# Two PSUM banks for the output sums of the third stage, and the router's logits in the ring banks

### Which function is being tuned?

```python
value = (norm_kv @ W_dv).reshape(B, S, NH, VD)
out = jnp.einsum('bhqk,bhkd->bhqd', attn, value)
x = x + out.transpose(0, 2, 1, 3).reshape(b, sq, NH * VD) @ W_o
...
h = _rmsnorm(_layernorm(x), rms_weight)      # LayerNorm ahead of the block, RMSNorm in it
logits = ht @ router_w
sh = jax.nn.silu(ht @ sw_gate) * (ht @ sw_up) @ sw_down
```

### Which lines change?

The output sums get two banks, `lv_out0` and `lv_out1`, used by the parity of the tile. The bank `lv_lg` is gone: the logits are now computed in `ring[3]`, and their transposes are written to `ring[0]`. The waits follow: the output products wait for the add of the tile before the last, the fourth gate/up product for the copy of the logits, the transposes for the first silu, and the first down product for the copy of the transposed logits.

```diff
@@ -1311,8 +1311,9 @@
 
     ring = [pb(f"lv_ring{i}", [P, H], F32) for i in range(4)]
     pv_ps = [pb(f"lv_pv{i}", [P, H], F32) for i in range(2)]
-    out_ps = pb("lv_out", [P, H], F32)
-    lg_ps = pb("lv_lg", [P, H], F32)
+    out_ps = [pb(f"lv_out{i}", [P, H], F32) for i in range(2)]
+    lg_ps = ring[2 * FC - 1]
+    lgT_ps = ring[0]
 
     names = """const_in wo_in1 wr_in wgu_in wd_in x1_in p_in0 p_in1 n_in0 n_in1 h_out base_out zeroed
         wvo_mm wvo_hi wvo_lo w_hi w_lo n_hi n_lo pv_mm o_hi o_lo out_mm x2 moments copied stats hn hT_mm hT_hi
@@ -1595,7 +1596,7 @@
                 dve.wait_ge(s["hn"], g * TG + t + 1)
                 dve.wait_ge(s["copied"], g * TG + t + 1)
                 dve.wait_ge(s["out_mm"], g * TG + t + 1)
-                nc.vector.tensor_tensor(x2[:, t, :], out_ps[:, :], xres[:, t, :], ALU.add).then_inc(s["x2"], 1)
+                nc.vector.tensor_tensor(x2[:, t, :], out_ps[t % 2][:, :], xres[:, t, :], ALU.add).then_inc(s["x2"], 1)
 
             def moments(g, t):
                 dve.wait_ge(s["x2"], g * TG + t + 1)
@@ -1648,7 +1649,7 @@
             def router(g):
                 dve.wait_ge(s["lgT_mm"], g + 1)
                 dst = logits[:, g * TG:(g + 1) * TG, :] if isinstance(g, int) else logits[:, bass.ds(g * TG, TG), :]
-                nc.vector.tensor_copy(dst, lg_ps[:, 0:TG * E].rearrange("p (t e) -> p t e", t=TG)).then_inc(s["logits"], 1)
+                nc.vector.tensor_copy(dst, lgT_ps[:, 0:TG * E].rearrange("p (t e) -> p t e", t=TG)).then_inc(s["logits"], 1)
 
             def base(g, t):
                 if t == 0:
@@ -1744,11 +1745,11 @@
                 n = g * TG + t
                 if q == 0:
                     pe.wait_ge(s["o_lo"], n * BT + BT)
-                    if not (first(g) and t == 0):
-
-                        pe.wait_ge(s["x2"], n)
+                    if not (first(g) and t < 2):
+
+                        pe.wait_ge(s["x2"], n - 1)
                 for i in range(q * HP, (q + 1) * HP):
-                    last = product(nc, out_ps[:, :], both(oT, every, t % 2, i, every), both(wvo, every, i, every),
+                    last = product(nc, out_ps[t % 2][:, :], both(oT, every, t % 2, i, every), both(wvo, every, i, every),
                                    i == 0, i == NH - 1)
                 if q == BT - 1:
                     last.then_inc(s["out_mm"], 1)
@@ -1764,13 +1765,14 @@
 
             def router(g):
                 pe.wait_ge(s["hT_lo"], g * TG + TG)
-
-                pe.wait_ge(s["logits"], g + 1)
                 for c in range(HC):
                     last = product(nc, lg_ps[:, :], router_weights(wr, c), both(hT, every, c, every), c == 0, c == HC - 1)
                 last.then_inc(s["lg_mm"], 1)
 
             def shared_up(g, m):
+                if m == 2 * FC - 1:
+
+                    pe.wait_ge(s["lg_sb"], g + 1)
                 for c in range(HC):
                     last = product(nc, ring[m][:, :], both(wgu, every, c, slice(m * P, (m + 1) * P)),
                                    both(hT, every, c, every), c == 0, c == HC - 1)
@@ -1778,13 +1780,17 @@
 
             def logit_transposes(g):
                 pe.wait_ge(s["lg_sb"], g + 1)
+                pe.wait_ge(s["silu"], g * FC + 1)
                 settle(pe, s["settled_pe"])
                 for t in range(TG):
-                    last = nc.tensor.transpose(lg_ps[:, t * E:(t + 1) * E], lgT[:, t * P:(t + 1) * P], ident[0:E, 0:E])
+                    last = nc.tensor.transpose(lgT_ps[:, t * E:(t + 1) * E], lgT[:, t * P:(t + 1) * P], ident[0:E, 0:E])
                 last.then_inc(s["lgT_mm"], 1)
 
             def shared_down(g, t):
                 pe.wait_ge(s["a_lo"], g * FC + FC)
+                if t == 0:
+
+                    pe.wait_ge(s["logits"], g + 2)
                 for m in range(FC):
                     last = product(nc, ring[t][:, :], both(aT, every, m, slice(t * P, (t + 1) * P)),
                                    both(wd, every, m, every), m == 0, m == FC - 1)
```

### What does the profiler show before the change?

How to read it: one execution, slowest core, us unless ns; L and a number is a source line. 1 busy time by engine, 2 the same in 40 slices (tenths; PEclk the granted TensorE clock), 3 DMA queues, 4 the chain that set the end, 5 groups by cost and what they waited for, 6 DMA issues and landing times. The chain is left out here.

```text
span 2076.5 us, 33633 instructions
## 1 busy us (share of the span) xinstructions
PE 1810.3 (87%) x11572; PEld 1390.1 (67%) x11573; DVE 1055.8 (51%) x2197; ACT 823.9 (40%) x1471; POOL 500.3 (24%) x432
## 2 busy tenths in 40 slices
PE   5999998599999999959999999999842798899885
PEld 4777775587777778727777777877632565566653
DVE  6776774447776666764444345344349422222221
ACT  5776674445545545342332232232134132222221
POOL 4222321023332233310000000000015244444443
PEclk9999999899999999979999999999976899999998
DMA  3221231401111111263343344144042244544443
GB/s 127 76 82 66 78 114 56 133 22 66 45 56 56 45 66 40 87 202 82 87 113 97 77 117 117 38 117 118 21 181 118 56 87 85 90 85 88 91 86 61
DMA packets 95422, 178.08 MB, mean 86 GB/s; under 512 B 8976, under 2 KB 28176, under 8 KB 92944
## 3 DMA queue, kind: packets, MB, share of 16 engines
q1 hardware_dynamic: 79248, 139.73, 21.0%
q0 software_dynamic: 16128, 37.76, 10.0%
HBM read 114.02 MB, written 63.44 MB: 85 GB/s over the span
## 5 line engine op out<-in xcount | busy, mean ns | idle before, releaser
L1588 DVE TENSOR_TENSOR lv_oT<-lv_pv,lv_oT 128x512 fp32r<-128x512 f32 x128 | 88.1, 690 | 267.3 <-ACT lv_oT L1478 264.5
L1478 ACT CAST lv_oT<-lv_pv 128x512 fp32r<-128x512 f32 x128 | 75.2, 588 | 355.2 <-PE lv_pv L1740 355.2
L113 PE MATMUL lv_out<-lv_wvo,lv_oT 128*128 128x512 f32 x512 | 205.7, 402 | 9.2 <-DVE lv_x L1598 8.6
L115 PE MATMUL lv_out<-lv_wvo,lv_oT 128*128 128x512 f32 x512 | 204.0, 399 | 0.0
L114 PE MATMUL lv_out<-lv_wvo,lv_oT 128*128 128x512 f32 x512 | 203.3, 397 | 0.0
L1440 POOL COPY front<-lv_x 128x512 f32<-128x512 f32 x32 | 18.6, 617 | 579.6 <-DMA out<-front 499.0
L1949 POOL DMA_INDIRECT out<-ex_y,ex_to_row x72 | 114.4, 1589 | 165.2 <-DMA out<-ex_y,ex_to_row 123.4
L2227 PE MATMUL ex_y_ps<-ex_wd,ex_aT 128*128 x288 | 141.0, 613 | 9.0 <-issue 8.4
L2153 DVE TENSOR_TENSOR ex_gated<-ex_gu_ps,ex_gated 128x256 f32<-128x256 f32 x72 | 30.6, 425 | 203.9 <-ACT ex_gated L2010 203.9
L113 PE MATMUL ex_gu_ps<-ex_wgu,ex_hT 128*128 x288 | 120.7, 419 | 3.5 <-DVE ex_hT L2148 2.1
L113 PEld LDWEIGHTS lv_out<-lv_wvo,lv_oT 128*128 128x128 f32 x512 | 97.9, 191 | 36.2 <-issue 15.2
(11 more groups left out here) (322 smaller groups left out, 4564.0 us busy)
## 6 DMA issues: line engine op xcount, KB each, us to landing
lv_probs<-probs SPq DMA_DIRECT2D x96, 256.0 KB, 3.9
probs<-ls_parts SPq DMA_DIRECT2D x64, 256.0 KB, 2.1
front<-in_x SPq DMA_DIRECT2D x8, 1024.0 KB, 5.2
xa_xres<-in_x SPq DMA_DIRECT2D x8, 1024.0 KB, 5.1
front<-x SPq DMA_DIRECT2D x8, 1024.0 KB, 5.7
lv_xres<-x SPq DMA_DIRECT2D x8, 1024.0 KB, 7.9
h<-front SPq DMA_DIRECT2D x8, 1024.0 KB, 4.3
ex_wgu<-in_ex_Wgu SPq DMA_DIRECT2D x8, 1024.0 KB, 14.9
```

Source lines behind the costliest of these rows:

```text
L113: nc.tensor.matmul(out, a[0], b[0], start=first, stop=False)
L115: return nc.tensor.matmul(out, a[1], b[0], start=False, stop=last)
L1478: nc.scalar.copy(oT[0][:, t % 2, :, b * S:(b + 1) * S], pv_ps[b % 2][:, :].rearrange("p (h q) -> p h q", h=NH)).then_inc(s["o_hi"], 1)
L1588: nc.vector.tensor_tensor(oT[1][part], pv_ps[b % 2][:, :].rearrange("p (h q) -> p h q", h=NH), oT[0][part].bitcast(F32), ALU.subtract).the ...
```

### How long did it take before?

| | |
|---|---|
| time, median of 3 | 2080.14 us (2078.71 to 2081.51) |
| the profiled execution: time, span | 2078.36 us, 2076.5 us |
| granted TensorE clock, mean | 0.955 |
| PE, DVE, ACT, POOL busy (share of the span) | 87%, 51%, 40%, 24% |
| output products (L113, L114, L115 into `lv_out`), first to last start | 931.3 to 1496.1 us |
| PE busy from 1195 to 1495 us | 291.44 us |

### What happened to the run time?

Change in run time: -0.96%.

| | before | after |
|---|---|---|
| time, median | 2079.43 us (2077.14 to 2081.51) | 2059.90 us (2059.59 to 2060.74) |
| profiled execution: time, span | 2078.36, 2076.5 us | 2060.74, 2059.0 us |
| first to last start of an output product | 931.4 to 1496.1: 564.7 us | 931.2 to 1476.7: 545.6 us |

The ratio is 0.9904 (95% interval 0.9892 to 0.9916): 19.5 us faster, where 12.5 had been forecast; the range had its lower end at 2064.5. Ahead of the first output product the two traces differ by 0.2 us. Between the first and the last output product they differ by 19.1 us: the gain lies there. (Behind it the profiled execution after is 1.9 us longer; it has two stretches of 3.4 us at half clock there, from 1492.9 and from 1510.0 us, that a second trace of the same kernel doesn't have.)

The account below looks back on a forecast made before the run. TensorE was taken to set the pace in the third stage. About 11.9 us for twelve gaps and 1 us for second pauses were given as 2080 - 12.5 = 2067.5 us, range 2064.5 to 2073.5.

Parts of the forecast that it names:

- turns that wait for the add alone: Third stage, first output product at a tile's turn: twelve gaps waiting for VectorE's add vanish, about 11.9 us.
- pause behind the pv product: Turns also waiting for the latents' split: output product starts 0.38 us late, about five times more, 1.9 at most, counted 1.
- this stays: Turns of the second kind: the wait for the latents' split ahead of the pv product (7 waits, 10.1 us) remains.
- The price of a turn: One wait for the add at a turn costs 0.90 + 0.09 = 0.99 us, though recorded as 0.74.
- TensorE would only arrive earlier at a wait that doesn't move: Main doubt, at the latents' split: only five gaps of the first group's period stay won, time about 2075 us.
- the new waits on the ring banks bind: Strongest way to no gain: these waits cost over 1.5 us in each of eight groups, 2080 or more, up to 2083.

### Why was the prediction right in its direction and too small?

The main cause of the measured outcome is the wait that the change takes away: TensorE's first output product of a tile no longer waits for VectorE's add out of the only bank of sums. With the banks as changed, but that wait put back at every tile, the kernel took 0.9990 of the time before (0.9980 to 1.0001), where the change takes 0.9904. The new banks, the logits in the ring and the moved waits neither gain nor cost anything that this shows.

The step of the prediction that failed is its sum: it priced the lost waits of the output products and put everything around them at nothing. It had no term for TensorE's clock, which gave 4.8 us, and it held the next wait, that for the split of the latents, to be fixed, which gave 1.7 us. Its 12.5 us were stated for terms that add up to 12.9, with no source for the difference.

A turn is the place where TensorE goes from the output products of one tile to those of the next, with the pv product (probabilities times latents) between them. At eleven turns it waited only behind the pv product, for the add. At six others it waited first ahead of the pv product, for VectorE's split of the latents, and then behind it. From the first to the last output product it is 564.7 us before and 545.6 after. The two traces have the same 2387 matmuls there in the same order, and comparing them start by start splits the 19.1 us up:

| part | forecast | from the two traces |
|---|---|---|
| turns that wait for the add alone, 11 of them | 11.9 us (12 counted) | 10.80 us |
| pause behind the pv product, at 6 turns | 1 us | 2.36 us |
| wait for the split of the latents, at 6 turns | 0 ("this stays") | 1.71 us |
| half clock behind 3 of the 6 turns | not seen | 4.75 us |
| beginning of the run, longer after | not seen | -0.44 us |
| rest | | -0.04 us |

**The price of a turn** was right: forecast at 0.99 us from a recorded wait of 0.74, it was 0.97 at nine of the eleven turns, 1.34 and 0.74 at the other two. The count was one too high: the twelfth recorded wait (0.31 us) was the second pause of a turn of the other kind, which the prediction's next term already held. With the wait put back at the first tile of seven groups alone, seven recorded waits of 0.74 us returned, and the run of output products grew by 8.2 us: 6.8 for them, most of the rest for a longer chain on VectorE.

**The pause behind the pv product** was sized too small. The prediction measured 0.38 us at one turn, took it five times, 1.9 us at most, and then counted 1 without a reason. Six turns had it, worth 0.34 to 0.37 us at five and 0.56 at one. With the wait put back at the second tile of seven groups, these six turns gave 2.4 us again.

**"This stays" was wrong.** The prediction took the wait for the split of the latents as fixed. It fell by 0.3 to 0.5 us at five of six turns and rose by 0.4 at the last. The chain on VectorE ahead of it starts from the sums of a pv product (in the traces of before and of after its first operation waits for ScalarE's copy of them), so it moved forward with TensorE; GpSimd's copy of the group moved with respect to it and slowed three of its small operations instead of four at those five turns, and four instead of three at the last (0.3 to 0.6 us each, mostly 0.5, instead of 0.16). At the turn looked at above all, from that first operation to the end of the split it took 9.26 us before and 8.85 after. With the wait at the first tile put back, four were slowed again at the five turns, three at the last, and the split's wait rose from 6.0 to 7.6 us in all. The Trainium skill, "SBUF — State Buffer", section "Who interferes with whom", says that a VectorE instruction with two SBUF inputs contends with a GpSimd instruction that reads SBUF. The traces agree for the slowed operations with two inputs (TENSOR_TENSOR, 0.51 to 0.53 us) and for the low part, which reads one of its two inputs from PSUM and kept 0.69 us; a TENSOR_SCALAR with a single input was slowed as well (0.54 before, 0.47 after).

**The clock was left out.** The largest missing term is 4.8 us: in the trace of before, three stretches of 3.4 us ran at a granted clock of 0.50, that is 1.2 GHz instead of 2.4, each shortly behind a turn in which TensorE had stood for 1.5 to 1.6 us ahead of the pv product and 0.4 us behind it. Each cost 1.6 us. Over windows of 70 us the granted clock of that trace reads 1.00 or 0.98, which looks like nothing; the windows of 0.98 are those in which the three stretches lie. Over all traces (pauses by the starts) it was:

| pauses at the turn | kernel | followed by half clock |
|---|---|---|
| 1.5 to 1.7 us, then 0.4 | before, two traces; changed, with the old wait at every tile | 3, 3 and 2 of 5 each: 8 of 15 |
| 0.9 to 1.2 us, then 0.6 | the sixth turn of the same three | 0 of 3 |
| 2.2 to 2.5 us alone | changed, with two more operations on VectorE | 2 of 6 |
| 1.5 to 1.6 us alone | changed, with the old wait at the first tile of the groups | 0 of 5 |
| 1.0 to 1.3 us, then 0.4 to 0.6 | changed, with the old wait at the second tile | 0 of 6 |
| 1.0 to 1.3 us alone | changed, two traces | 0 of 12 |

So the change, which takes the second pause away and shortens the first, took the half clock away as well; how much of that each of the two does is open, as five or six turns are few. The Trainium skill, "TensorE: Matmul & The Clock Gate", section "What's actually happening", describes two states, half rate when the engine has been idle and full rate when it has been busy; the two levels agree with these rows. Which of several equal pauses is followed by the lower level was not settled, and their length alone does not tell it: the two traces of the kernel before disagree on the fourth and the fifth turn.

**The doubts** of the prediction, that TensorE would only arrive earlier at a wait that doesn't move (2075 us), or that the new waits on the ring banks bind (up to 2083 us), both failed. The chain moved with TensorE; and with all these new waits in place and the old one back the time was 0.9990 of that of before, not longer.

With the clock and the moving wait in the sum the forecast would have been 12.9 + 1.7 + 4.8 = 19.4 us, against 19.5 measured. Part of that closeness is luck: 1.1 us too many for the turns stand against 1.4 too few for the pause behind the pv product, and two of the three traces with the old wait at every tile have three stretches at half clock, the third has two.

### What carries over to other kernels?

Price a short wait of TensorE by the starts of the products around it, and then look at the granted clock in narrow windows behind each pause, since taking away a pause of 0.4 us and shortening a longer one next to it can also take away a stretch at half rate that costs more than both (here 1.6 us, against 0.4 and 0.4). Before calling a neighbouring wait fixed, ask from where its chain starts: if it starts from the engine that you speed up, it moves along, and it may meet other work of a third engine on the way. Here the second bank for sums was worth about 1 us at each turn that had no other work to cover the add, 0.4 us at those where TensorE had just waited for the split, and nothing at the others.

### What was not expected of the hardware?

- Half clock came behind pauses of 1.5 + 0.4 us and of 2.3 us, but only behind some: 8 of 15 and 2 of 6. Each such stretch lasted 3.4 us, in which TensorE ran 9 to 11 products instead of 18 to 20, and each of the ten cost 1.6 us by the starts.
- The first output product behind a pause of 0.4 to 1.3 us is itself followed late, 0.31 to 0.32 us instead of 0.23, in every trace where the pause was there.
- VectorE's operations on 128x4 elements took 0.47 to 0.54 us instead of 0.16 while GpSimd copied 128x512 tiles (at the turns shown; 0.3 to 0.6 in all traces); the low part from PSUM kept its 0.69 us beside the same copy.
